# Moving gathers, tile products and a depthwise convolution between the engines at the start of the last layer

**Trace summary.** How to read it: one execution, slowest core, us unless ns; L and a number is a source line. 1 busy time by engine, 2 the same in 40 slices (tenths; PEclk the granted TensorE clock), 3 DMA queues, 4 the chain that set the end, 5 groups by cost and what they waited for, 6 DMA issues and landing times.

```text
span 1703.4 us, 22917 instructions
## 1 busy us (share of the span) xinstructions
PE 1314.2 (77%) x7856; PEld 919.4 (54%) x7898; DVE 1163.5 (68%) x1512; ACT 415.7 (24%) x1287; POOL 1001.4 (59%) x981
## 2 busy tenths in 40 slices
PE   5888999488998888688865676887677868767765
PEld 2345555244444444334454565876567666666665
DVE  4667678679999999999987635744455444554444
ACT  2241000213343432343431221222112212121111
POOL 4256568222344442325577777777777777777772
PEclk9889999789999999989986787999887988878887
DMA  4041000011112111133365688688777878777773
GB/s 151 25 162 38 2 0 0 0 45 38 45 32 57 57 52 30 32 113 106 116 194 158 193 269 245 211 247 247 230 229 211 262 232 248 209 238 211 210 210 115
DMA packets 111112, 232.84 MB, mean 137 GB/s; under 512 B 14676, under 2 KB 60500, under 8 KB 110748
## 3 DMA queue, kind: packets, MB, share of 16 engines
q0 software_dynamic: 58176, 191.30, 38.0%
q1 hardware_dynamic: 52828, 40.17, 7.5%
HBM read 205.15 MB, written 26.26 MB: 136 GB/s over the span
## 4 chain that ended last, share of the span: by engine, by line
POOL 34%; PE 19%; issue 17%; DVE 7%; DMA 1%; ACT 1%; another core or an unknown queue 0%; POOLq 0%; DVEq 0%; ACTq 0%
POOL code_region L1784 14%; POOL late_region L1784 7%; POOL max_region L1784 6%; POOL early_region L1784 6%; PE score L1217 5%; PE score L1218 5%; PE score L1216 5%; DVE max_region L1617 3%; PE score L1237 2%; PE turn_ps L1122 1%; DVE x L267 1%; DVE code_region L1652 1%; DVE n_stats L152 1%; ACT late_region L1299 0%; PE turn_ps L1246 0%
## 5 line engine op out<-in xcount | busy, mean ns | idle before, releaser
L1617 DVE SCALAR_TENSOR_TENSOR max_region<-score,nc,max_region 128x512 f32<-128x512 f32 x504 | 347.6, 743 | 35.1 <-PE score L1218 32.7
L1784 POOL DMA_INDIRECT code_region<-corners,lead_region x261 | 263.8, 1011 | 79.5 <-issue 78.6
L1652 DVE TENSOR_TENSOR code_region<-score,code_region 128x4608 f32<-128x4608 f32 x29 | 143.6, 4956 | 114.2 <-DMA code_region<-corners,lead_region 113.8
L675 POOL TENSOR_TENSOR prod_acc<-prod_acc,prod_pool 128x752 f32<-128x752 f32 (+8 forms) x112 | 149.0, 1330 | 107.3 <-DVE prod_pool L648 99.9
L1237 PE MATMUL score<-ident,code_region 128*128 128x128 f32 x1044 | 145.9, 309 | 54.7 <-DVE code_region L1652 54.6
L1237 PEld LDWEIGHTS score<-ident,code_region 128*128 128x128 f32 x1044 | 140.1, 163 | 60.8 <-DVE code_region L1652 60.1
L1410 ACT COPY code_region<-score 128x384 f32<-128x384 f32 x144 | 68.6, 479 | 374.5 <-PE score L1237 374.5
L1784 POOL DMA_INDIRECT early_region<-corners,lead_region x135 | 127.7, 946 | 41.0 <-issue 40.7
L1784 POOL DMA_INDIRECT max_region<-corners,lead_region x126 | 120.5, 957 | 38.3 <-issue 37.8
L1784 POOL DMA_INDIRECT late_region<-corners,lead_region x126 | 119.2, 946 | 39.6 <-issue 38.1
L1715 POOL DMA_INDIRECT late_region<-code_rows,block_id x36 | 38.2, 1060 | 160.9 <-DVE block_id L1470 101.8
(11 more groups left out here) (200 smaller groups left out, 2592.0 us busy)
## 6 DMA issues: line engine op xcount, KB each, us to landing
corners<-lead_region SPq DMA_DIRECT2D x72, 192.0 KB
corners<-lead_region SPq DMA_DIRECT2D x8, 576.0 KB
code_region<-corners,lead_region POOLq DMA_INDIRECT x261
code_rows<-codes_n SPq DMA_DIRECT2D x8, 516.0 KB, 4.2
codes_t<-in_codes_t SPq DMA_DIRECT2D x8, 512.0 KB, 3.7
codes_n<-in_codes SPq DMA_DIRECT2D x8, 512.0 KB, 4.6
x<-in_x SPq DMA_DIRECT2D x2, 1152.0 KB, 6.6
out<-x SPq DMA_DIRECT2D x4, 576.0 KB, 3.4
```

The source lines that it names most:

```text
L675: pool.tensor_tensor(to, to, v, ALU.add).then_inc(pooled, 1)
L1617: dve.scalar_tensor_tensor(r, score[SLOT[k]][:], nc2[:, m:m + 1], r, ALU.add, ALU.max).then_inc(dve_took, 1)
L1652: dve.tensor_tensor(q4, bc(wps[:, u * n:(u + 1) * n], P), q4, ALU.mult).then_inc(weighted, 1)
L1784: pool.indirect_dma_start(quads[T % SLOTS][:, k, :], None, table[j].rearrange("n s c -> n (s c)"), bass.IndirectOffsetOnAxis(index[j % B][ ...
```

**Timings so far.**

| | before |
|---|---|
| median of three | 1701.14 us (1700.87 to 1709.92) |
| the profiled execution | 1705.44 us, span 1703.4 us |
| mean granted TensorE clock | 0.891 |
| TensorE / VectorE busy | 77% / 68% of the span |
| ScalarE / GpSimd busy | 24% / 59% of the span |
| chain that ended last | GpSimd 34%, TensorE 19%, issue 17%, VectorE 7% |

**Computes.**

```python
x = x + L0(gn(x))            # convolution, dynamic dilated taps, 1x1 convolution, batch norm
x = x + L1(gn(x))            # nearest of 8192 codes for every point: a search with scores, then a gather
x = x + L2(gn(x))            # per image and channel: a 3x3 depthwise convolution; its 9 weights come
                             # from relu(pooled @ Wk.T + bk)
x = x + L3(gn(x))            # twice: offsets = conv3x3, deformable 3x3 convolution, group norm, relu
# deformable convolution: 9 taps per point, 4 bilinear corners each, gathered at (y0, x0) .. (y0+1, x0+1)
out = einsum('bckhw,ock->bohw', sampled, weight)
```

**Change tried.**

- Image 1's depthwise convolution: before, nine VectorE instructions over the whole image. After, ScalarE builds nine diagonal 128x128 matrices from the nine weights, TensorE does nine matmuls for each of six chunks of 384 points, and VectorE adds each chunk's sum to x.
- Thirty gathers of job 0 (tiles 0 to 2 and three of tile 3) are issued before the last score; before it was 18. Tile 1 gets places of its own (three pieces), and the five slots rotate differently.
- The last search chunk's four code fetches get four buffers instead of two; offsets and positions of chunk 1 are worked out inside the search, those of chunks 2 to 5 together afterwards.
- While job 1 is prepared, VectorE is one tile ahead of TensorE; before, both took the same tile between two preparations. TensorE does tile 5 after image 1's norm instead of before it.

```diff
         gathered = TAPS * QUAD
+        t0, t1 = carve(region_code[:, 2 * gathered:], [3 * P] * 2)
+        tap1, y1 = carve(region_max[:, gathered:], [TAPS * P, HW])
+        y1_quads = y1[:, 0:4 * QUAD]
+        last_cand = [c0, c1, region_late[:, 0:PER * ROW], tap1[:, 0:PER * ROW]]
         quads = [r[:, at:at + gathered].rearrange("p (k q) -> p k q", k=TAPS) for r, at in (
             (region_early, 0), (region_code, 0), (region_code, gathered), (region_max, 0), (region_late, 0))]
         SLOTS = len(quads)
-        t0, t1 = carve(region_code[:, 2 * gathered:], [3 * P] * 2)
+        early_quads = (xt[:, 0:4 * QUAD], region_early[:, gathered:gathered + QUAD], y1_quads)
+
+        def cand_of(n, u):
+
+            return last_cand[u] if n == NPX else cand[u % 2]
+
+        def cand_sem(n, u):
+
+            if n < NPX:
+                return cand_in[u % 2], 16 * (2 * (n - 1) + u // 2 + 1)
+            return cand_in[u], 16 * (2 * (NPX - 1) + 1 if u < 2 else 1)
+
+        def slot(T):
+
+            return 0 if T == 0 else (T - 1) % SLOTS
+
+        def quad(T, k):
+
+            if T != 1:
+                return quads[slot(T)][:, k, :]
+            at = 0 if k < 4 else 4 if k == 4 else 5
+            return early_quads[(k > 3) + (k > 4)][:, (k - at) * QUAD:(k - at + 1) * QUAD]
+
+        def quads_of(T):
+
+            return 16 * TAPS * (1 if T < 2 else (T - 1) // SLOTS + 1)
         tap0, t2 = carve(runs, [TAPS * P, 3 * P])
-        tap1, y1 = carve(region_max[:, gathered:], [TAPS * P, HW])
         turned_x = [t0, t1, t2]
         w_tap = [v.rearrange("p (t o) -> p t o", t=TAPS) for v in (tap0, tap1)]
...
 
                 pe.wait_ge(loaded, 16 * len(loads))
                 pe.wait_ge(relued, 2)
                 pe.wait_ge(x_saved, 1 + NCH)
-                pe.wait_ge(off_saved, 1)
-                offset_conv(0, 0, off_lead)
+                pe.wait_ge(off_saved, 1 + r)
+                pe.wait_ge(pos_ready, 1 + r)
+                offset_conv(0, r, off_lead)
...
+                for r, conv_at, turn_at in ((0, (1, 1, 15), (1, 2, 4)), (1, (2, 0, 3), (2, 0, 14))):
+                    if at == conv_at:
+                        lead_conv(r)
+                    if at == turn_at:
+                        prepare(0, r, "turn")
...
-                for q in range(1, NCH):
+                for q in range(2, NCH):
                     prepare(0, q, "conv")
-                    if q > 1:
-                        tile(0, (q - 2) // TPC, (q - 2) % TPC)
-                    if q < NCH - 1:
-                        prepare(0, q, "turn")
+                    prepare(0, q, "turn")
+                tile(0, 0, 0)
                 turn_zq(NPX)
                 pe.wait_ge(delta_ready, 1 + NPX)
                 depthwise.pe_norm(pe, 1, dps)
-                prepare(0, NCH - 1, "turn")
                 depthwise.pe_kernels(pe, 1, dps)
-                tile(0, 1, 1)
-                tile(0, 1, 2)
+                tile(0, 0, 1)
+                pe.wait_ge(diag_ready, TAPS)
+                pe.wait_ge(depthwise.applied, 2)
+                for r in range(NCH):
+                    if r % 2 == 0:
+                        T = 2 + r // 2
+                        tile(0, T // TPC, T % TPC)
+                    if r > 1:
+                        pe.wait_ge(taps_added, r - 1)
+                    for k in range(TAPS):
+                        mm = pe.matmul(tap_sums[r % 2], depthwise.wk[:, k, :], window(1, r, k),
+                                       start=k == 0, stop=k == TAPS - 1)
+                    mm.then_inc(taps_summed, 1)
                 norm(1)
-                tile(0, 2, 0)
+                tile(0, 5 // TPC, 5 % TPC)
                 prepare(1, 0, "x")
                 prepare(1, 0, "conv")
                 for q in range(NCH):
-                    tile(0, (7 + q) // TPC, (7 + q) % TPC)
+                    tile(0, (6 + q) // TPC, (6 + q) % TPC)
                     prepare(1, q, "turn")
                     if q + 1 < NCH:
                         prepare(1, q + 1, "x")
                         prepare(1, q + 1, "conv")
-                for t in range(7 + NCH, ITILES):
+                for t in range(6 + NCH, ITILES):
                     tile(0, t // TPC, t % TPC)
...
-                prepare(0, 2, "conv")
+                for q in range(2, NCH - 1):
+                    prepare(0, q, "conv")
                 sum_products(NPX, 0)
-                sum_products(NPX, 1)
+                prepare(0, NCH - 1, "conv")
+                for u in range(1, PXT):
+                    sum_products(NPX, u)
                 tile(0, 0, 0)
-                prepare(0, 3, "conv")
-                tile(0, 0, 1)
-                sum_products(NPX, 2)
-                sum_products(NPX, 3)
-                prepare(0, 4, "conv")
-                tile(0, 0, 2)
-                prepare(0, 5, "conv")
-                tile(0, 1, 0)
                 depthwise.act_norm(act, 1)
-                tile(0, 1, 1)
-                tile(0, 1, 2)
+                act.wait_ge(depthwise.kern_saved, 2)
+                for k in range(TAPS):
+                    act.activation(depthwise.wk[:, k, :], ident, ACT.Identity, scale=depthwise.kern[:, k:k + 1])\
+                        .then_inc(diag_ready, 1)
+                for T in range(1, 5):
+                    tile(0, T // TPC, T % TPC)
                 norm(1)
-                tile(0, 2, 0)
+                tile(0, 5 // TPC, 5 % TPC)
                 prepare(1, 0, "x")
                 prepare(1, 0, "conv")
...
+                    prepare(0, 1, "turn")
+                if at == (2, 1, 7):
+                    place(0, 1, 1)
+                if at == (2, 1, 14):
+                    weigh(0, 1, 1)
 
             parts = {(0, 12): (find, 0), (0, 14): (place_block, 0), (1, 2): (find, 1), (1, 4): (place_block, 1),
                      (1, 6): (find, 2), (1, 8): (place_block, 2), (1, 10): (find, 3), (1, 12): (place_block, 3),
...
                 if j < 0:
-                    dve.wait_ge(depthwise.done[b], TAPS)
+                    dve.wait_ge(taps_added, NCH)
...
                     dve.tensor_copy(wps, weights[j % B][:, r * (TPC * n):(r + 1) * (TPC * n)]).then_inc(wps_ready, 1)
-                q4 = quads[T % SLOTS].rearrange("p k (j c) -> p (k j) c", c=P)
-                dve.wait_ge(quads_in[T % SLOTS], 16 * TAPS * (T // SLOTS + 1))
+                dve.wait_ge(early_in if T == 1 else quads_in[slot(T)], quads_of(T))
                 dve.wait_ge(wps_ready, chunk_no(j, r) + 1)
-                dve.tensor_tensor(q4, bc(wps[:, u * n:(u + 1) * n], P), q4, ALU.mult).then_inc(weighted, 1)
+                if T != 1:
+                    q4 = quads[slot(T)].rearrange("p k (j c) -> p (k j) c", c=P)
+                    dve.tensor_tensor(q4, bc(wps[:, u * n:(u + 1) * n], P), q4, ALU.mult).then_inc(weighted, 1)
+                    return
+                at = u * n
+                for i, part in enumerate(early_quads):
+                    q4 = part.rearrange("p (j c) -> p j c", c=P)
+                    m = part.shape[-1] // P
+                    dve.tensor_tensor(q4, bc(wps[:, at:at + m], P), q4, ALU.mult)\
+                        .then_inc(weighted if i == 2 else early_weighted, 1)
+                    at += m
 
             def first_job():
 
@@ -1657,39 +1719,42 @@
                 for u in range(PXT):
                     find(NPX, u)
                     place_block(NPX, u)
+                    if u:
+                        prepare(0, 1 + u, "turn")
+                    else:
+                        add(NPX - 1)
+                for u in range(PXT):
+                    multiply(NPX, u)
+                prepare(0, NCH - 1, "turn")
                 tile(0, 0, 0)
-                multiply(NPX, 0)
-                multiply(NPX, 1)
-                locate(1)
+                for u in range(PXT):
+                    choose(NPX, u)
+                place(0, 2, 4)
                 tile(0, 0, 1)
-                choose(NPX, 0)
-                choose(NPX, 1)
-                multiply(NPX, 2)
-                multiply(NPX, 3)
-                locate(2)
-                tile(0, 0, 2)
-                choose(NPX, 2)
-                choose(NPX, 3)
-                locate(3)
-                tile(0, 1, 0)
-                locate(4)
                 subtract_z(NPX)
                 add(NPX)
                 depthwise.norm.dve_moments(dve, x[:, 1, :])
                 depthwise.dve_norm(dve, 1, dps)
-                locate(5)
                 depthwise.dve_kernels(dve, 1, dps)
-                for t in range(TAPS):
-                    if t in (3, 6):
-                        tile(0, 1, t // 3)
-                    depthwise.tap(dve, 1, t)
+                tile(0, 0, 2)
+                for r in range(NCH):
+                    if r % 2 == 0:
+                        T = 3 + r // 2
+                        tile(0, T // TPC, T % TPC)
+                    if r == 2:
+                        weigh(0, 2, 4)
```

(125 more changed lines are left out.)

**Predicted.** GpSimd's gather stream was taken to bound the kernel from the last score on. Gains against the longer norm chain left tile 18 about 3 us later, less some double-counted slack: 1702 us predicted, range 1686 to 1714 us.

**Outcome.**

| | before | changed |
|---|---|---|
| median (18 runs each) | 1704.24 us | 1711.39 us |
| the profiled execution | 1705.44 us, span 1703.4 us | 1708.75 us, span 1706.9 us |
| TensorE / VectorE busy | 77% / 68% | 78% / 67% |
| GpSimd busy | 59% | 58% |

A forecast was written before the change was run, and what follows sets the result against it.

The forecast's parts named there:

- The stream of gathers decides from tile 18 on: GpSimd, job 0: from tile 18 at 1068.3 us, 54 tiles follow without a gap, 608 us; its start moves the end.
- A sum costs 5.8 us, a tile 5.94 us: TensorE, image 1's taps: 18 matmuls of 384 columns take 5.8 us, six chunks 35 us; tiles 1 to 4 add 24 us.
- From the last code to the norm 79 us: Chain through image 1's norm, now TensorE's alone: 79 us from last code to finished norm, ending near 977 us, 21 us later.
- Tile 10 waits for tile 5 until 981 us, tile 18 starts at 1071 us: GpSimd: tile 10 waits for tile 5's transposes after the norm; tile 18 starts about 1071 us against 1068.3 us, +3 us.
- The preparation loop goes from 13.6 to 10.4 us, 18 us less over six chunks: Job 1's preparation: VectorE's 5 us multiply leaves the loop, in which VectorE idled 8.50 us a chunk waiting for TensorE.
- The last code is added 7 us earlier: After the search: twelve gathers leave that stretch, 15 us, about 9 from idle GpSimd time; last code at 898 instead of 905.1 us.
- Fifteen microseconds come back from gathers beside the taps: GpSimd: VectorE's long tap instructions slow gathers to 2.35-3.33 us; without them about 15 us come back.
- Some slack was counted twice, so the sum comes out under 3 us: Tile 18's start: +3 us, less a little for slack counted twice.
- The strongest way to the other side: If TensorE's norm chain does not hold tile 10 back, gathers alone bring tile 18 to 1045-1050 us, time to 1680 us; no separate chance given.

**Why the prediction held.**

The forecast was 1702 us, within 1686 to 1714, and most likely (46%) no change beyond half a per cent; measured were 1711.39 us against 1704.24 us before, 0.38% slower. The main cause of that outcome: image 1's depthwise taps as diagonal matmuls put 35 us of work on TensorE, in one queue with the tiles; the norm that ends this queue comes 25 us later, and tile 10's gathers, which need tile 5's slot, wait 13.5 us for TensorE to transpose tile 5 behind that norm. With the taps back on VectorE and all else kept, the kernel took 1700.58 us, 10.4 us less than the changed one. With only three of nine taps summed it took 22 us less. The rest of the change gains a little: with the taps on VectorE it is 0.23% faster than the kernel before.

The mechanism was foreseen, and the two largest terms nearly cancelled as forecast. The centre was too low all the same: the forecast had tile 18's gathers start less than 3 us later, and they start 7.9 us later. That this still fell inside half a per cent, which is 8.5 us, is in part the width of that band.

Point by point:

- *The stream of gathers decides from tile 18 on.* It held: in the changed kernel 607 us lead from tile 18's first gather (1073.46 us) to the end of the last gather (1680.57 us), without a wait over 0.3 us. The shift of tile 18 against the changed kernel goes with the change in time, to within 3 us in each of five variants: taps back on VectorE, 12.8 us earlier and 10.4 us less; three taps, 23.8 us earlier and 22 us less; tile 5 ahead of the norm, 2.8 us earlier and 3.0 us less; VectorE on TensorE's tile, 14.7 us later and 13 us more; twelve gathers issued later, 1.0 us earlier and 3.6 us less.
- *A sum costs 5.8 us, a tile 5.94 us.* Measured 5.81 and 5.94 us. The sum's price was worked out from twelve records of 128 columns in 1.34 us, for 18 records of 384; that working gives 6.0 us, not the 5.8 us written, so the last digit is luck.
- *From the last code to the norm 79 us.* Measured 79.6 us, against 51.4 us before. The terms that were named, 51 less 33 plus 35 plus 24, add up to 77. What they leave out is tile 1, priced like the others at 5.94 us: it held TensorE 8.7 us (910.19 to 918.89 us), the first 4.3 us of it at a granted clock of 0.50 of full speed.
- *Tile 10 waits for tile 5 until 981 us, tile 18 starts at 1071 us.* Measured 983.4 and 1073.5 us; but these times were forecast on the trace of the kernel before, which came to tile 0 2.8 us later. On its scale they are 986.2 and 1076.2 us, 5 us later than forecast: 3.7 us from the last code (next point but one), 0.6 us from the chain to the norm and 0.8 us from the norm to tile 10.
- *The preparation loop goes from 13.6 to 10.4 us, 18 us less over six chunks* (six times 3.2 us are 19). Measured 9.65 us. The gain is real: undone alone it costs 13 us. But it comes behind tile 10, where GpSimd's 11.26 us a tile bounds, so only what kept the tiles from lagging counted.
- *The last code is added 7 us earlier.* This term was mis-sized: counted from tile 0's first gather it came 3.4 us earlier (104.9 against 108.3 us). It is the largest part of the 5 us. The last chunk's search became 4.4 us longer. By the traces, 2.1 us are there already in its first step, in which TensorE now also does chunk 1's offset convolution (2.13 us before, behind the search), 3.3 us once VectorE has done chunk 1's five position instructions in the second step, and the rest comes later; VectorE and TensorE both have little slack in the search. That the gathers pulled ahead had lengthened the search, as I then supposed, is not borne out: with twelve of them taken out again the search grew by another 4.5 us, 3.3 us of it in two small VectorE instructions that now met GpSimd's multiplies (1.47 and 2.18 us instead of 0.18 us each). What share of the 4.4 us each moved piece has was not tried by itself.
- *Fifteen microseconds come back from gathers beside the taps.* They did as gathers (with the taps back on VectorE, GpSimd's rows of 2.2 to 3.3 us are there again), but the stream then waited 28 us for TensorE in the same stretch. A faster stream reached a slower consumer.
- *Some slack was counted twice, so the sum comes out under 3 us.* It came out at 7.9 us for tile 18. In the two profiled executions the end gave 1.6 us back, for which the forecast has no term: after its last gather the changed kernel needed 26.3 us, that of before 28.1 us, and the last tile's transposes took 4.15 us at a granted clock of 1.00 in the one and 5.82 us at 0.71 in the other.

The strongest way to the other side, tile 10 not held back and about 1680 us, is nearly what the run with three of nine taps showed: 1688.22 us, with 2.08 us of wait left at tile 10 and tile 18's first gather at 1052.4 us on the scale of the kernel before, where the forecast had 1045 to 1050 us.

**What to carry to other kernels.**

Before work is moved to an idle engine, ask what stands behind it in that engine's queue and who waits for that: here TensorE had been busy 24 of 57 us, but the moved work, 35 us, was in series with four tiles that a full ring of buffers needed. A busy share says that there is room, not that the chain gets shorter: VectorE's nine taps took 24 us of the chain, TensorE's six sums 35 us. And in a ring of slots, the consumer of tile n bounds the producer of tile n + 5: moving a tile's place behind a barrier (the norm) sends the barrier's time to the producer.

**What the runs showed of the hardware.**

- VectorE and GpSimd hold each other up both ways. Gathers took 2.2 to 3.3 us instead of 0.95 us while VectorE ran the taps' long instructions with both tensors in SBUF; VectorE's small tensor-scalar instructions took 1.47 and 2.18 us instead of 0.18 us while GpSimd multiplied. The Trainium skill (GPSIMD Engine Reference, Specifications) says that the SBUF interfaces are shared, with contention for VectorE instructions in a two-port mode or with two SBUF inputs. On instructions with two SBUF inputs the traces agree: beside the taps the gathers were slow, and the additions and tile products of the changed kernel from 900 us on, which read one operand from PSUM, left them at 0.94 to 0.96 us, but for a single one of 1.03 us. The two tensor-scalar instructions read one tensor only; whether they ran in a two-port mode no run here shows.
- Eighteen matmul records of 384 columns take 5.97 us when their matrices are 128 wide, but the offset convolution's eighteen, 32 wide in four column groups, take 2.13 us. The Trainium skill (TensorEngine Tiling (Array Packing), Theoretical Speedup) gives up to four times for a small dimension of 32 or less; here it was 2.8 times. So the convolution's row is no price for a sum of diagonal matrices of the same length.
- TensorE's granted clock in the stretch from 903 to 960 us was 0.65 before and 0.89 in the changed kernel, where the engine ran on without a pause from 910.19 us: 0.50 (1.2 GHz) up to 914.50 us and 1.00 (2.4 GHz) from 924 to 972 us. After it had idled for 4.2 us, tile 5's 36 transposes took 6.21 us at 0.66; those of tile 3, behind other matmuls, took 4.09 us at 1.00.
